# LayerNorm of batch 1 earlier, clears on ScalarE and split expert gathers in an adaLN block with attention and expert-choice routing

### What is the reference?

```python
mod = (_silu(c) @ wmod).reshape(8, 6, 1, -1)
sa, ca, ga, sb, cb, gb = (mod[:, i] for i in range(6))
ga = (2 * (ga >= 0) - 1) * jnp.maximum(jnp.abs(ga), 0.25)
gb = (2 * (gb >= 0) - 1) * jnp.maximum(jnp.abs(gb), 0.25)
h = _layernorm(x) * (1 + ca) + sa
x = x + ga * attn(h)
h = _layernorm(x) * (1 + cb) + sb
x = x + gb * ffn(h)

# attn: 16 heads
probs = softmax(Q @ K.T / sqrt(8))
intervened = probs.at[:, :, :, 0].set(0.0)
intervened = intervened / clip(intervened.sum(-1), 1e-9)
out = (probs + 0.5 * (intervened - probs)) @ V @ Wo.T + bo

# ffn: N = 4096 tokens, E = 8, k = N / E = 512
route_prob = softmax(xf @ Ws + bs).T
route_vals, routes = top_k(route_prob, k)
xin = xf[routes]
h = gelu(xin @ W1 + b1)
out = (h @ W2 + b2) * route_vals[..., None]
final = zeros(N, D).at[routes.reshape(-1)].add(out)
```

### What does the change do?

- Order at the start: batch 1's statistics come ahead of batch 0's query, and its normalisation directly behind batch 0's row maxima; x of batch 1 is loaded earlier. Five loads are issued by ScalarE's queue.
- The gate work (signs, values, 1 + cb) moves from in front of this normalisation into batch 0's body on VectorE; the products with the gates move there on GpSimd. Their scratch `sgn` lies elsewhere.
- The second buffers of `q_aug`, `k_aug` and `v_aug` are cleared by ScalarE. GpSimd clears `v_aug[0]` only after batch 0's rows are normalised, and `k_aug[0]` ahead of the first `rstd`.
- Batch 0's keys go to a bank of `s_ps`, and TensorE makes them ahead of the modulations and values; four of the eight modulations come behind the bounds, in the order of the diff.
- Experts: VectorE makes all of expert 0's columns, and prepares expert 2 ahead of expert 0's gates; TensorE makes expert 2's indices in the midst of expert 0's second half; the gathers of experts 5, 6 and 7 are split around scatters 2, 3 and 4; GpSimd's loop is written out.

```diff
-        sgn = k_aug[1].rearrange("p a n -> p (a n)").bitcast(F32)[:, 0:B * 2 * D].rearrange(
+        sgn = qk_aug[:, 4, :, :].rearrange("p a n -> p (a n)").bitcast(F32)[:, 0:B * 2 * D].rearrange(
             "p (b i d) -> p b i d", i=2, d=D)
...
         stack_zeroed = [sem(f"stack_zeroed{i}") for i in range(2)]
+        v_zeroed = [sem(f"v_zeroed{i}") for i in range(2)]
...
             load_x(0)
-            for dst, src in ((ct_sb[:, :], ct), (wmod_sb[:, 0:2 * D], wmod[:, 0:2 * D]), (cst[:, 0:P], consts[:, 0:P])):
+            for dst, src in ((wmod_sb[:, 0:2 * D], wmod[:, 0:2 * D]), (cst[:, 0:P], consts[:, 0:P])):
                 sp.dma_start(dst, src).then_inc(s["mod_in"], 16)
...
-            sp.dma_start(wqk_in[0][:, :], wq).then_inc(s["w_in"], 16)
             bias_column(0, bq)
-            for dst, src in ((wv_sb[:, :], wv), (bv_b[:, :], bv.to_broadcast([P, D])), (wqk_in[1][:, :], wk)):
-                sp.dma_start(dst, src).then_inc(s["w_in"], 16)
             bias_column(1, bk)
-            for dst, src in ((cst[:, P:C_N], consts[:, P:C_N]), (wmod_sb[:, 2 * D:6 * D], wmod[:, 2 * D:6 * D])):
-                sp.dma_start(dst, src).then_inc(s["rest_in"], 16)
+            sp.dma_start(wmod_sb[:, 2 * D:6 * D], wmod[:, 2 * D:6 * D]).then_inc(s["rest_in"], 16)
+            load_x(1)
+            sp.dma_start(cst[:, P:C_N], consts[:, P:C_N]).then_inc(s["rest_in"], 16)
             sp.wait_ge(s["ws_cleared"], 1)
...
                 sp.dma_start(dst, src).then_inc(s["late_in"], 16)
-            load_x(1)
...
         def _(act):
-            act.wait_ge(s["mod_in"], 48)
+            act.dma_start(ct_sb[:, :], ct).then_inc(s["ct_in"], 16)
+            for dst, src in ((wqk_in[0][:, :], wq), (wqk_in[1][:, :], wk), (wv_sb[:, :], wv),
+                             (bv_b[:, :], bv.to_broadcast([P, D]))):
+                act.dma_start(dst, src).then_inc(s["w_in"], 16)
+            act.wait_ge(s["ct_in"], 16)
             nc.scalar.activation(silu[:, 0, :], ct_sb[:, :], ACT.Exp, scale=-1.0).then_inc(s["e_silu"], 1)
...
                                      ).then_inc(s["w_sorted"], 1)
-            for b in range(B):
-                act.wait_ge(s["mod_done"], b + 1)
-                nc.scalar.activation(mod_b[:, b, :, :], pv_ps[:, b % 2, :].rearrange("p (c d) -> p c d", d=D), ACT.Copy
-                                     ).then_inc(s["mod_read"], 1)
...
+            def read_modulations(first_b, end_b):
+                for b in range(first_b, end_b):
+                    act.wait_ge(s["mod_done"], b + 1)
+                    nc.scalar.activation(mod_b[:, b, :, :], pv_ps[:, b % 2, :].rearrange("p (c d) -> p c d", d=D), ACT.Copy
+                                         ).then_inc(s["mod_read"], 1)
+            def zero(dst, done):
+                nc.scalar.activation(dst, cst[:, 0:1].to_broadcast([P, L * HP // 2]), ACT.Copy, scale=0.0).then_inc(done, 1)
+            act.wait_ge(s["mod_in"], 32)
+            zero(q_aug[1].rearrange("p a n -> p (a n)").bitcast(F32), stack_zeroed[1])
+            zero(k_aug[1].rearrange("p a n -> p (a n)").bitcast(F32), stack_zeroed[1])
+            zero(v_aug[1][:, :, :, :].rearrange("p t h c -> p (t h c)"), v_zeroed[1])
+            read_modulations(0, B)
...
-            def clear_values(i):
-                nc.gpsimd.memset(v_aug[i][:, :, :, :], 0.0).then_inc(s["v_zeroed"], 1)
-                pool.wait_ge(s["v_zeroed"], i + 1)
+            def value_ones(i):
+                pool.wait_ge(v_zeroed[i], 1)
                 nc.gpsimd.memset(v_aug[i][:, :, :, 2 * DK:2 * DK + 2], 2.0).then_inc(s["v_ones"], 1)
...
             zero(q_aug[0], stack_zeroed[0])
+            zero(k_aug[0], stack_zeroed[0])
...
             def modulate2(b):
+                if first(b):
+                    pool.wait_ge(s["cb_done"], 1)
                 pool.wait_ge(s["xhat2_ready"], 4 * (b.n + 1))
...
             rstd(ve1, rs1, mv1, 0, "aggr1", "ve1_done", "rstd1")
-            zero(k_aug[0], stack_zeroed[0])
-            clear_values(0)
+            pool.wait_ge(s["xhat_ready"], T)
+            nc.gpsimd.memset(v_aug[0][:, :, :, :], 0.0).then_inc(v_zeroed[0], 1)
+            value_ones(0)
+            rstd(ve1, rs1, mv1, 1, "aggr1", "ve1_done", "rstd1")
             values(b0)
-            zero(q_aug[1], stack_zeroed[1])
-            clear_values(1)
-            rstd(ve1, rs1, mv1, 1, "aggr1", "ve1_done", "rstd1")
-            pool.wait_ge(s["ga_done"], 1)
-            zero(k_aug[1], stack_zeroed[1])
-            pool.wait_ge(s["late_in"], 96)
...
-                                    bo_b[:, :].rearrange("p (a d) -> p a d", a=1).to_broadcast([P, B, D]),
+            value_ones(1)
+            def gate_products():
+                pool.wait_ge(s["ga_done"], 1)
+                pool.wait_ge(s["late_in"], 96)
+                nc.gpsimd.tensor_tensor(gabo[:, :, :], mod_b[:, :, 0, :],
+                                        bo_b[:, :].rearrange("p (a d) -> p a d", a=1).to_broadcast([P, B, D]),
+                                        ALU.mult).then_inc(s["gabo_done"], 1)
+                residual(b0)
+                residual(Batch(1))
+                nc.gpsimd.tensor_tensor(wo_g[:, :, :], mod_b[:, :, 0, :],
+                                        wo_sb[:, :].rearrange("p (a d) -> p a d", a=1).to_broadcast([P, B, D]),
+                                        ALU.mult).then_inc(s["wog_done"], 1)
...
                     split_q(nx)
-                    residual(nx)
+                    if not first(b):
+                        residual(nx)
                 if not first(b):
...
                     modulate2(pv)
+                if first(b):
+                    gate_products()
                 if not last(b):
...
-            def gather(e, q):
-                pool.wait_ge(s["idx_ready"], 2 * e + 2)
-                if not isinstance(e, int) or e >= 2:
-                    pool.wait_ge(s["xg_t_done"], e - 1)
-                    pool.wait_ge(s["gate_ready"], e - 1)
-                hold(pool)
-                for c in range(CC):
+            def gather(e, tiles):
+                q = e % 2
+                if tiles.start == 0:
+                    pool.wait_ge(s["idx_ready"], 2 * e + 2)
+                    if e >= 2:
+                        pool.wait_ge(s["xg_t_done"], e - 1)
+                        pool.wait_ge(s["gate_ready"], e - 1)
+                    hold(pool)
+                for c in range(CC)[tiles]:
                     nc.gpsimd.indirect_dma_start(
...
-            def scatter(e, q):
+            def scatter(e):
                 pool.wait_ge(s["ysc_ready"], e + 1)
-                if not isinstance(e, int) or e >= 1:
+                if e >= 1:
                     for c in range(CC):
...
                 for c in range(CC):
-                    scatter_tile(q, c)
+                    scatter_tile(e % 2, c)
...
-            def pair(e, more):
-                for q in range(2):
-                    if more:
-                        gather(e + q + 2, q)
-                    if q or not isinstance(e, int) or e >= 1:
-                        scatter(e + q - 1, 1 - q)
-            number_columns(nc.gpsimd, pool, 0, 0)
-            gather(0, 0)
-            gather(1, 1)
-            pair(0, True)
-            with pool.Fori(1, E // 2 - 1) as i:
-                pair(2 * i, True)
-            pair(E - 2, False)
+            every = slice(0, CC)
+            for e in range(4):
+                gather(e, every)
+            scatter(0)
+            gather(4, every)
+            scatter(1)
+            gather(5, slice(0, 3))
+            scatter(2)
+            gather(5, slice(3, CC))
+            gather(6, slice(0, 2))
+            scatter(3)
+            gather(6, slice(2, CC))
+            gather(7, slice(0, 1))
+            scatter(4)
+            gather(7, slice(1, CC))
+            scatter(5)
+            scatter(6)
...
-            def k_split(b):
+            def k_split(b, src):
                 dve.wait_ge(s["k_done"], 2 * b.n + 2)
...
                 bias = cols[:, 1:2]
-                nc.vector.tensor_scalar(k_parts[0][:, :], m_ps[:, 0, :], bias, None, ALU.add).then_inc(s["k_split"], 1)
+                nc.vector.tensor_scalar(k_parts[0][:, :], src, bias, None, ALU.add).then_inc(s["k_split"], 1)
                 dve.wait_ge(s["k_split"], SPLIT * b.n + 1)
-                nc.vector.scalar_tensor_tensor(k_rest[:, :], m_ps[:, 0, :], bias, k_parts[0][:, :], ALU.add, ALU.subtract
+                nc.vector.scalar_tensor_tensor(k_rest[:, :], src, bias, k_parts[0][:, :], ALU.add, ALU.subtract
                                                ).then_inc(s["k_split"], 1)
...
                 if isinstance(b.n, int) and b.n < 2:
-                    dve.wait_ge(s["v_zeroed"], b.n + 1)
+                    dve.wait_ge(v_zeroed[b.n], 1)
                 if b.at_least(2):
...
                 nc.vector.tensor_copy(dst[:, :], cst[:, c0:c0 + w]).then_inc(s["cast_done"], 1)
+            ln1(Batch(1))
```

(86 more changed lines are left out.)

### Where does the old version spend its time?

The page is one execution under the profiler, slowest core; times in us unless marked ns, Lnnn a source line. Parts: engine busy times, 40 slices in busy tenths (PEclk is TensorE's granted clock), DMA queues, the critical chain, the costliest instruction groups (busy, mean ns, idle before and its releaser), DMA issues.

```text
span 485.9 us, 8469 instructions
## 1 busy us (share of the span) xinstructions
PE 357.7 (74%) x2953; PEld 132.9 (27%) x2953; DVE 286.3 (59%) x829; ACT 287.7 (59%) x333; POOL 196.8 (40%) x191
## 2 busy tenths in 40 slices
PE   1926999999999999999999898310027899787700
PEld 1401222323223223232233121100016445333400
DVE  5784646757857757577576345689966665311000
ACT  1243999999999999999999997000004334223300
POOL 6175312512505414225135021200026688888654
PEclk9975999999999999999999999555556999888955
DMA  4400401404306015033051100240003346345322
GB/s 111 130 26 24 130 26 34 123 24 122 100 1 195 27 55 143 26 110 90 1 148 53 41 28 3 66 131 0 1 0 89 112 95 142 66 107 107 28 26 22
DMA packets 40720, 33.57 MB, mean 69 GB/s; under 512 B 4420, under 2 KB 38500, under 8 KB 40676
## 3 DMA queue, kind: packets, MB, share of 16 engines
q1 hardware_dynamic: 34532, 26.56, 19.2%
q0 software_dynamic: 6144, 6.43, 7.8%
HBM read 11.70 MB, written 8.52 MB: 42 GB/s over the span
## 4 chain that ended last, share of the span: by engine, by line
PE 30%; ACT 22%; issue 13%; DVE 10%; POOL 10%; DMA 5%; POOLq 1%; DVEq 0%; ACTq 0%
ACT probs L461 21%; PE pv_ps L1407 11%; PE s_ps L1393 8%; POOL out L688 7%; DMA out<-qk_aug,idx_out 4%; PE m_ps L1303 4%; DVE qk_aug L1121 3%; POOL qk_aug L674 2%; PE pv_ps L1584 2%; PE m_ps L1308 2%; DMA qk_aug<-h_rows,idx_in 2%; PE s_ps L1563 1%; DVE xhat L721 1%; PE m_ps L1540 1%; DVE cand L1136 1%
## 5 line engine op out<-in xcount | busy, mean ns | idle before, releaser
L461 ACT ACTIVATE probs<-s_ps 128x1024 f32<-128x1024 f32 x256 | 245.1, 1024 | 29.3 <-PE s_ps L1393 28.1
L1407 PE MATMUL pv_ps<-probs,v_aug 128*32 128x512 f32 x1024 | 138.4, 608 | 0.1
L1393 PE MATMUL s_ps<-qk_aug 64*128 64x512 bf16 x512 | 93.4, 388 | 16.2 <-ACT probs L461 10.1
L688 POOL DMA_INDIRECT out<-qk_aug,idx_out x32 | 52.3, 1636 | 16.6 <-issue 8.8
L1393 PEld LDWEIGHTS s_ps<-qk_aug 64*128 64x128 bf16 x512 | 24.1, 93 | 108.1 <-ACT probs L461 77.7
L854 DVE STREAM_TRANSPOSE pv_sb<-pv_ps 128x512 f32<-128x512 f32 x32 | 22.9, 715 | 50.8 <-PE pv_ps L1407 50.8
L674 POOL DMA_INDIRECT qk_aug<-h_rows,idx_in x32 | 33.4, 1044 | 17.1 <-DVE idx_in L1239 8.6
L580 POOL CAST q_part<-qf 128x512 bf16<-128x512 f32 x7 | 4.3, 609 | 80.4 <-DVE qf L753 80.4
L508 ACT ACTIVATE qk_aug<-m_ps 128x256 f32<-128x256 f32 x1 | 0.4, 383 | 53.5 <-PE m_ps L1569 53.5
L1584 PE MATMUL pv_ps<-probs,qk_aug 128*128 128x512 f32 x56 | 30.0, 687 | 0.0
L1407 PEld LDWEIGHTS pv_ps<-probs,v_aug 128*32 128x32 f32 x1024 | 20.9, 108 | 32.6 <-issue 23.9
(11 more groups left out here) (195 smaller groups left out, 537.2 us busy)
## 6 DMA issues: line engine op xcount, KB each, us to landing
qk_aug<-q_part SPq DMA_DIRECT2D x48, 128.0 KB, 2.4
qk_aug<-k_part SPq DMA_DIRECT2D x48, 128.0 KB, 2.4
h_rows<-h2e SPq DMA_DIRECT2D x8, 528.0 KB, 3.0
qk_aug<-in_w SPq DMA_DIRECT2D x16, 256.0 KB, 3.6
x_in_sb<-in_x SPq DMA_DIRECT2D x8, 256.0 KB, 3.0
out<-x SPq DMA_DIRECT2D x8, 256.0 KB, 2.5
qk_aug<-h_rows,idx_in POOLq DMA_INDIRECT x32, 2.8
out<-qk_aug,idx_out POOLq DMA_INDIRECT x32, 3.3
```

The lines of the kernel that those rows point to most:

```text
L461: nc.scalar.activation(probs[u % 4][:, 2 * half:2 * half + 2, :], s_ps[:, 2 * half:2 * half + 2, :], ACT.Exp).then_inc(s["exp_done"], 1)
L688: nc.gpsimd.indirect_dma_start(out[:, :], bass.IndirectOffsetOnAxis(ap=idx_out[q][:, c:c + 1], axis=0), y_sc[q][:, c, :], None, compute_op ...
L1393: ins = mm(s_ps[:, SIDES * half + side, :], side_rows(k_aug[b.par], side, hp, slice(kt * P, (kt + 1) * P)), side_rows(q_aug[b.par], side, ...
L1407: ins = mm(pv_ps[32 * j:32 * j + VC, hg % 2, :], v_aug[b.par][:, kt, hg * HG + j, :], probs[u % 4][:, j, :], start=kt == 0, stop=kt == T - ...
```

### What were the times without the change?

| quantity | before |
|---|---|
| time, median of 3 runs | 487.81 us (486.68 to 488.81) |
| time of the profiled execution | 487.72 us |
| its span | 485.9 us |
| mean granted TensorE clock | 0.878 |
| TensorE busy | 357.7 us (74%) |
| VectorE busy | 286.3 us (59%) |
| ScalarE busy | 287.7 us (59%) |
| GpSimd busy | 196.8 us (40%) |

### Faster or slower?

The edit saved 3.0% of the run time.

The changed kernel takes 472.77 us (median of 4 runs, 471.82 to 474.03) against 487.25 us before (485.87 to 488.81) on the same chips: a ratio of 0.9704, 95% interval 0.9662 to 0.9745, or 14.5 us less. The span of the profiled execution fell from 485.9 to 471.6 us.

What follows compares the result with a forecast made beforehand. The attention was taken as set by ScalarE's exponentials and TensorE together, and unchanged. Gains of 10.5 + 2.7 - 1.5 + 2.3 + 0.7 = 14.7 us, taken as 13.3, gave 474.5 us, range 470.5 to 479.5.

Steps and rivals of the forecast that it cites:

- The pause goes as a whole: At the start: with batch 1's normalisation ahead of the gates and GpSimd's clears gone, nearly all of ScalarE's pause goes, about 10.5 us.
- The first normalisation: Before the first scores: four tiles take 1.4 us instead of 4.13 beside a GpSimd clear, 2.7 us gained on VectorE's chain.
- The gate work given back in batch 0's body: 7.7 us of gate work moves into VectorE's idle time there; batch 1's bound comes later, an estimated 1.5 us lost.
- The split gathers: Expert stage: three gathers moved into GpSimd's idle time shorten three intervals by 1.25 us each, lengthen one by 1.5: 2.3 gained.
- Expert 0's columns: Expert stage: columns move from GpSimd to VectorE, whose one-hot work then ends last: 0.7 us gained.
- Expert 2 prepared earlier: Expert stage: gains nothing, since expert 1's last gather sets the order of work behind it.
- The sum: Whole kernel: the terms for the start, batch 0's body and the expert stage add up to 14.7 us gained.
- the discount: Whole kernel: of the summed 14.7 us only 13.3 were taken, as some waits may reappear.

### Why was the prediction right, and where its terms were off?

The prediction was 474.5 us with a range of 470.5 to 479.5; the kernel takes 472.77 us, 14.5 us less than before.

**The main cause of the gain.** Before the change ScalarE and TensorE stood idle for over 10 us near the start, because TensorE had to transpose batch 1's normalised rows and VectorE made them late. Two things made them late, and each was measured. With the five gate operations alone put back ahead of the normalisation, TensorE's transposes of batch 1 moved from 27.34 to 32.89 us, 5.6 us later. With GpSimd's clears and products put back as well, the normalisation took 5.41 us instead of 1.11, the transposes moved on to 37.41 us, and the kernel took 480.9 us, 8.1 more than the changed one; in the traces 7.1 of them are there when TensorE transposes batch 2's rows. That is about half of the gain of 14.5 us. The first normalisation (2.3 us by the same mark) and the expert stage (3.0) follow below; of the 14.3 us by which the profiled spans differ, the remaining 1.9 were not returned by any of these kernels.

**The pause goes as a whole, 10.5 us.** Right. From the first scores to the transposes of batch 1's rows there were 12.4 us before and are 1.9 now: 10.5 less. The prediction named both parts, the order of the operations and GpSimd's clears leaving the stretch, and its condition, that the normalisation of batch 1 ends before the third exponential does, held: it ends at 24.2 us, before the first exponential starts at 25.85.

**The first normalisation, 2.7 us.** Right. The prediction took the 4.13 us as stretched by one clear of 1.80 us of GpSimd; there were two clears beside it. It takes 1.11 us now (1.4 predicted), and the first transposes start 2.95 us earlier. That the loads came over two queues was not the cause: with the two clears put back beside this normalisation, and the loads left as they are now, it took 4.13 us again, the first transposes came 2.8 us later, and the profiled span was 2.3 us longer. The time rose by 3.8 us, with a spread of 3.3 us over its runs.

The normalisation's tiles show how it happens: before the change one tile, of a kind that takes 0.34 us undisturbed, took 3.56 us while two clears of 1.80 us each ran on GpSimd. The Trainium skill, "SBUF — State Buffer", section "Who interferes with whom", says that a `tensor_scalar` of VectorE can enter a two-port mode, that it then needs a pair of ports which GpSimd uses too, and that whoever issues second "fully blocks" until the first is done. The trace agrees with that for the first clear: it started at 6.72 us, the tile at 6.79. But the tile didn't end when this clear did, at 8.52 us; it ended at about 10.35, just behind the second clear at 10.27, so the measured hold was longer than until the first is done. The clears on ScalarE (two in 3.69 us, from 6.70 us) ran beside the changed kernel's normalisation without such a stretch. That it is this pair of ports which held the tile is the account of the Trainium skill; the runs show that the clears' place decides.

**The gate work given back in batch 0's body, 1.5 us.** The step was right in kind and too small: it costs 2.8 us there, since batch 0's body, from the transposes of batch 1's rows to those of batch 2's, went from 34.17 to 36.93 us. The prediction took VectorE's idle time in this body as room for 7.7 us of work. But two of the last three operations came ahead of the split of batch 1's keys, the third behind it and ahead of batch 1's bound, and all three grew beside GpSimd (1.66 instead of 1.23 us, 3.13 instead of 2.29, 2.85 instead of 0.69). TensorE waited 1.91 us for the square of the keys. Behind this wait the granted clock was lower:

```profile
40.00:44.50 4.50, 2.20 (x18) 0.46 (x16) 4.46 (x6) 4.04 (x5) 2.63 (x2) 1.00 0.00 0
44.50:49.00 4.50, 4.50 (x34) 1.11 (x38) 4.46 (x3) 1.94 (x2) 4.50 (x3) 0.62 0.45 118
```

(Stretches of the changed kernel: start and end, length, busy us of TensorE's matmuls, its weight loads, VectorE, ScalarE and GpSimd, then the granted clock.) It stood at 0.62 in the mean from 44.5 to 49 us, between the levels of 2.4 GHz (1.00 in the stretches around it) and 1.2 GHz (0.50), and two groups of eight matmuls that weigh values took 1.70 and 1.76 us instead of 1.07. With those three gate operations moved behind batch 1's bound, and the load of x for batch 2 behind the stacking transfers, the body took 33.9 us and the kernel 469.63 us. So the loss came from the place of the work and was no price of having it in this body. In the new place the three operations took 1.20, 2.29 and 0.69 us again, so the place also took them away from GpSimd's work. By an estimate from these durations and the key square's (0.76 us, 0.41 in the new place), up to 1.6 of the 1.91 us of waiting are this slowing and not the gate work's undisturbed length.

That it needs both moves was learned from a miss. With the gate operations moved alone, the wait ahead of the bounds vanished, but the kernel took 477.12 us: the load of x, which depends on the gates through GpSimd's product, stood in SyncE's queue ahead of batch 1's stacking transfers and made TensorE wait 6.16 us for the last of them.

**The split gathers, 2.3 us.** Right in mechanism, a little too large. From the first to the last group of scatters GpSimd needs 80.55 us instead of 82.21, 1.7 less; with the whole expert stage put back it was 82.13. In the other kernels with split gathers it was 80.54 to 81.41 us; they differ mostly ahead of the second group, where nothing is split, and behind it the gain is 1.4 to 1.9 us in all of them. The three shortened intervals gave 3.5 us (3 x 1.25 predicted), the lengthened one took 1.2 (1.5 predicted), and the missing 0.6 us are in the interval behind it: 0.4 of them are one scatter that took 1.97 us where it took 1.55 before.

**Expert 0's columns, 0.7 us.** Half of what they gave. From the first comparison of columns to the indices it takes 4.47 us instead of 5.99, and 5.98 with the stage put back: 1.5 us. The prediction compared only the ends of the two operands, columns on GpSimd at 360.8 us and one-hot rows of VectorE. It missed that TensorE can do the first 16 of its 32 index matmuls once the first half of the one-hot rows is there. TensorE's index matmuls, before and after:

```profile
360.93 1.85 PE L1540 MATMUL m_ps<-qk_aug 128*64 128x16 bf16 x32 [5.53 <-POOL qk_aug L315]
...
348.58 2.07 PE L1584 MATMUL m_ps<-qk_aug 128*64 128x16 bf16 x32 [3.79 <-DVE qk_aug L1258]
```

Before, with the columns last, all of their 1.85 us came behind them; now the matmuls start at 348.58 us while VectorE is still at the second half, which ends at 349.57 us.

**Expert 2 prepared earlier, nothing.** It held: with this order put back the first group of scatters came 26.09 us after the first gather, against 26.11 us. The kernel before took 26.76 us for this stretch; what shortened it by 0.65 us was not shown, and no term of the prediction holds it.

**The sum.** The terms gave 14.7 us, and 1.4 us were taken off for waits that might reappear. The waits did reappear, but inside the term for batch 0's body, 1.3 us more; the columns (0.8) and the start (0.5, by the first scores) gave about as much more than their terms. The split gathers gave 0.6 less, and the stretch up to the first scatter, which has no term, 0.65 more. Without the discount the sum would have been 0.2 us off, but that closeness is luck: errors of up to 1.3 us cancelled in it. With the discount it was 1.2 us short, and the range held the time.

### What carries over to other kernels?

Work moved off the critical chain into a stretch where its engine "has idle time" still needs a place: ask which result of that engine another one waits for next, put the moved work behind it, and follow what depends on the moved work through the queues that issue in order. Here the place was worth 3.0 us in one body, and one load left ahead of others in a queue turned it into a loss of 4.3 (2.4 of it by the start of batch 2's transposes). In this kernel clears on GpSimd were not free for VectorE (4.13 us of normalisation instead of 1.11): look at the longest tile of a group, not at its mean, to see whether one instruction was held by them.

### What did the hardware show beyond what was expected?

Two clears of GpSimd, 1.80 us each and one directly behind the other, held a VectorE instruction of 0.34 us for 3.56 us. The waiting instruction did not get its turn between them, in two kernels alike (3.556 and 3.557 us). It is not so between every two instructions of GpSimd. In the kernel before, batch 1's normalisation began beside a clear that ran from 34.91 to 37.19 us, with a product directly behind it:

```profile
35.54 1.79 DVE L721 TENSOR_SCALAR xhat<-x_in_sb,mv,rs 128x128 f32<-128x128 f32 x2
...
37.16 2.37 POOL L629 TENSOR_TENSOR gabo<-mod_b,bo_b 128x1024 f32<-128x1024 f32 x1
```

The two tiles that waited there were done at 37.33 us and did not wait for the product too; what makes the difference was not shown. And a wait of TensorE of 1.91 us was followed by 4.5 us at a mean granted clock of 0.62: the body lost 2.8 us where the wait alone accounts for 1.9.
